# Attention at three scales: where the two small results are enlarged and added to X

**Trace summary.** One profiled execution on the slowest core, in us unless ns is written; L12 is line 12 of the kernel. 1 busy time (PEld: TensorE's weight loads), 2 busy tenths in 40 slices (PEclk: granted clock), 3 DMA queues, 4 the chain that ended last, 5 costly groups with the idle time before them and its releaser, 6 DMA issues. The chain is left out here.

```text
span 6467.1 us, 77508 instructions
## 1 busy us (share of the span) xinstructions
PE 5083.2 (79%) x22442; PEld 2639.5 (41%) x22442; DVE 4970.1 (77%) x6243; ACT 3277.4 (51%) x3626; POOL 4744.4 (73%) x2140
## 2 busy tenths in 40 slices
PE   3888888888874888888888866852559899898980
PEld 1343333333332333333333335311336566566650
DVE  5999999999996999999999984016465665655548
ACT  3555555555543555555555530001447677677760
POOL 3999999999994999999999970000337677676760
PEclk9999999999997999999999995875879999999995
DMA  3555555555552555555555540861569999999991
GB/s 124 202 198 201 199 200 203 203 202 199 203 176 97 200 202 205 202 200 200 200 199 204 203 147 22 343 239 27 97 123 186 179 173 186 164 185 185 184 185 52
DMA packets 1414964, 1148.54 MB, mean 178 GB/s; under 512 B 1211624, under 2 KB 1216832, under 8 KB 1406656
## 3 DMA queue, kind: packets, MB, share of 16 engines
q1 hardware_dynamic: 1414850, 1147.21, 62.3%
HBM read 812.29 MB, written 20.68 MB: 129 GB/s over the span
## 5 line engine op out<-in xcount | busy, mean ns | idle before, releaser
L617 POOL TENSOR_TENSOR l_state<-l_state,l_c_row 128x1024 f32<-128x1024 f32 x1024 | 2404.3, 2366 | 72.6 <-DVE l_state L577 69.0
L1389 POOL TENSOR_TENSOR l3s_el<-l3s_s_sb,l3s_eh 128x1024 f16<-128x1024 f32 (+2 forms) x584 | 1168.5, 2011 | 1217.1 <-ACT l3s_s_sb L1374 1205.7
L453 PE MATMUL l_y_ps<-l_state,ident 128*128 128x512 f32 x4096 | 1987.8, 611 | 49.0 <-POOL l_state L617 48.2
L577 DVE TENSOR_TENSOR_SCAN l_state<-l_decay,l_b_ps 128x1024 f32<-128x1024 f32 x704 | 1608.7, 2285 | 74.8 <-ACT l_decay L533 3.4
L1397 DVE TENSOR_SCALAR_CACHE_REDUCE l3s_s_sb<-l3s_s_ps 128x512 f32<-128x512 f32 (+1 forms) x1096 | 753.8, 689 | 621.9 <-PE l3s_s_ps L1333 603.2
L453 PEld LDWEIGHTS l_y_ps<-l_state,ident 128*128 128x128 f32 x4096 | 781.5, 195 | 870.2 <-issue 676.6
L1346 PE MATMUL l3s_o_ps<-l3s_vt,l3s_et 128*128 128x257 f16 x4368 | 879.5, 279 | 191.0 <-DMA l3s_et<-l3s_el 125.1
L1373 ACT ACTIVATE l3s_eh<-l3s_s_sb,l3s_shift 128x1024 f16<-128x1024 f32 (+2 forms) x584 | 634.5, 1087 | 535.4 <-DMA l3s_et<-l3s_el 423.0
L563 DVE TENSOR_TENSOR l_b_ps<-l_dtu,l_b_ps 128x1024 f32<-128x1024 f32 x704 | 850.4, 1208 | 30.2 <-PE l_b_ps L441 28.4
L441 PE MATMUL l_b_ps<-l_bc,mamba_pick 128*128 128x512 f32 x1408 | 575.1, 491 | 295.5 <-DVE l_state L577 285.6
L1348 PE MATMUL l3s_o_ps<-l3s_vt,l3s_et 128*128 128x129 f16 x4368 | 788.6, 224 | 0.0
(11 more groups left out here) (335 smaller groups left out, 5428.1 us busy)
## 6 DMA issues: line engine op xcount, KB each, us to landing
l_c_row<-l_c_rows SPq DMA_DIRECT2D x1024, 512.0 KB, 3.9
l_b_row<-l_c_rows SPq DMA_DIRECT2D x320, 512.0 KB, 4.9
l_ring_a<-in_L_conv_W SPq DMA_DIRECT2D x28, 1024.0 KB, 11.1
l2b_ring_b<-in_L_conv_W SPq DMA_DIRECT2D x26, 1024.0 KB, 11.3
l_xs<-X SPq DMA_DIRECT2D x64, 256.0 KB, 5.3
l_ring_a<-in_L_conv_W SPq DMA_DIRECT2D x14, 704.0 KB, 12.7
l2b_ring_b<-in_L_conv_W SPq DMA_DIRECT2D x13, 704.0 KB, 12.7
l_ring_a<-in_L_conv_W SPq DMA_DIRECT2D x14, 640.0 KB, 12.1
```

The lines of the kernel that those rows point to most:

```text
L453: last = nc.tensor.matmul(y_ps[:, half(h)], C["ident"][:, :], state[:, s % STATES, half(h)], start=False, stop=(s == S - 1))
L577: nc.vector.tensor_tensor_scan(state[:, s % STATES, :], by, add, 0.0, ALU.mult, ALU.add).then_inc(s_scan, 1)
L617: nc.gpsimd.tensor_tensor(state[:, s % STATES, :], state[:, s % STATES, :], c_row[:, s % C_ROWS, :], ALU.mult).then_inc(s_hc, 1)
L1389: nc.gpsimd.tensor_tensor(el[:, part, off:off + EXPW], s_sb[:, par, j * EXPW:(j + 1) * EXPW], eh[:, part, off:off + EXPW], ALU.subtract).t ...
```

**Timings so far.**

| quantity | value |
|---|---|
| time, median of 3 | 6466.08 us (6462.25 to 6472.54) |
| the profiled execution | 6468.96 us, span 6467.1 us |
| TensorE, VectorE, ScalarE, GpSimd busy over the span | 79%, 77%, 51%, 73% |
| 5600 to 5900 us, inside the full-size attention: TensorE, VectorE, ScalarE, GpSimd busy | 286.30, 175.74, 232.21, 226.57 us |
| DMA engines' busy share there, and what they moved | 0.99, 186 GB/s |
| 5000 to 5300 us, with the first slots of a batch: TensorE, VectorE busy; DMA share | 268.94, 185.67 us; 0.97 |
| 6290 to 6467 us, the tail: TensorE, VectorE busy; DMA share | 5.39, 137.26 us; 0.16 |

**Reference program.**

```python
def _attention(x):
    B, C, H, W = x.shape
    xf = x.reshape(B, C, H * W)
    scores = jnp.einsum('bcn,bcm->bnm', xf, xf)
    attn = jax.nn.softmax(scores, axis=-1)
    out = jnp.einsum('bnm,bcm->bcn', attn, xf)
    return out.reshape(B, C, H, W)

out = jnp.zeros_like(x)                      # x is _gn(x), group norm
for scale in (4, 2, 1):
    block = _avg_pool(x, scale)
    block = _attention(block)
    block = jax.image.resize(block, (B, C, H, W), method='bilinear')
    out = out + block
...
x = x + _L3_conv_ref(_gn(x))
```

**Patch.** The small results are written with a border of one pixel that repeats their ends (`keep`), and parked in DRAM with it. During the full-size attention the SyncE queue reads the rows that a band needs (4 and 2 image rows and one above and below, 104 KB and 36 KB for the 128 partitions), and VectorE enlarges them and adds them to X in bands of 512 pixels, one band in every four slots, in eight pieces that stand between the score copies of the first three slots of the four. The rows stretched in height lie in the PSUM bank that was free. VectorE's loop now has four slots a round, two before; the stage behind the attention is gone.

```diff
 def attend(nc, sem, tag, X, C, scale_g, bias_g):
 
     n2, n4 = PIX // 4, PIX // 16
-    kept = {2: nc.dram_tensor(f"{tag}_kept2", (P, B * n2), fp32, kind="Internal").ap(),
-            4: nc.dram_tensor(f"{tag}_kept4", (P, B * n4), fp32, kind="Internal").ap()}
+    size = {k: (N // k + 2) ** 2 for k in (2, 4)}
+    kept = {k: nc.dram_tensor(f"{tag}_kept{k}", (P, B, size[k]), fp32, kind="Internal").ap() for k in (2, 4)}
     with Memory(nc, tag + "p") as pm:
         pooled = {2: pm.sb("pool2", [P, B, n2]), 4: pm.sb("pool4", [P, B, n4])}
-        result = {2: pm.sb("out2", [P, B, n2]), 4: pm.sb("out4", [P, B, n4])}
+        result = {k: pm.sb(f"out{k}", [P, B, size[k]]) for k in (2, 4)}
         average(nc, sem, tag, X, pooled, scale_g, bias_g)
         for scale, n in ((4, n4), (2, n2)):
             attention(nc, sem, f"{tag}s{scale}", C, n, pooled[scale], None, result[scale])
-        move(nc, sem, tag + "keep", [(kept[k], result[k][:, :, :].rearrange("p b n -> p (b n)")) for k in (2, 4)])
-    attention(nc, sem, f"{tag}s1", C, PIX, None, (X, scale_g, bias_g), None)
-    with Memory(nc, tag + "q") as pm:
-        result = {2: pm.sb("out2", [P, B, n2]), 4: pm.sb("out4", [P, B, n4])}
-        move(nc, sem, tag + "back", [(result[k][:, :, :].rearrange("p b n -> p (b n)"), kept[k]) for k in (2, 4)])
-        for scale in (2, 4):
-            enlarge(nc, sem, f"{tag}e{scale}", X, result[scale], scale)
-def move(nc, sem, tag, pairs):
-    s = sem(f"{tag}_moved")
+        keep(nc, sem, tag, kept, result)
+    attention(nc, sem, f"{tag}s1", C, PIX, None, (X, scale_g, bias_g, kept), None)
+def keep(nc, sem, tag, kept, result):
+    s_side = sem(f"{tag}_sides_copied")
+    s_edge = sem(f"{tag}_ends_copied")
+    s_kept = sem(f"{tag}_small_kept")
     with nc.Block() as block:
+        @block.vector
+        def _(dve):
+            views = []
+            for k in (4, 2):
+                w = N // k
+                view = result[k][:, :, :].rearrange("p b (y x) -> p b y x", x=w + 2)
+                views.append((w, view))
+                for to, at in ((0, 1), (w + 1, w)):
+                    nc.vector.tensor_copy(view[:, :, 1:w + 1, to], view[:, :, 1:w + 1, at]).then_inc(s_side, 1)
+            for n, (w, view) in enumerate(views):
+                dve.wait_ge(s_side, 2 * n + 2)
+                for to, at in ((0, 1), (w + 1, w)):
+                    nc.vector.tensor_copy(view[:, :, to, :], view[:, :, at, :]).then_inc(s_edge, 1)
         @block.sync
         def _(sp):
-            for dst, src in pairs:
-                sp.dma_start(dst, src).then_inc(s, 16)
-            sp.wait_ge(s, 16 * len(pairs))
+            for n, k in enumerate((4, 2)):
+                sp.wait_ge(s_edge, 2 * n + 2)
+                sp.dma_start(kept[k], result[k][:, :, :]).then_inc(s_kept, 16)
+            sp.wait_ge(s_kept, 32)
...
@@ -1242,8 +1255,11 @@
     LEAD = min(4, QT)
     with Memory(nc, tag) as m:
         if full:
-            X, scale_g, bias_g = full
+            X, scale_g, bias_g, kept = full
             xn = m.sb("xn", [P, W])
+            W2, W4 = N // 2 + 2, N // 4 + 2
+            small2 = m.sb("small2", [P, 6, W2])
+            small4 = m.sb("small4", [P, 4, W4])
...
+        if full:
+            band_ps = m.ps("band_ps", [P, BANK])
+            tall2 = band_ps[:, 0:8 * W2].rearrange("p (y s x) -> p y s x", s=2, x=W2)
+            tall4 = band_ps[:, 8 * W2:8 * (W2 + W4)].rearrange("p (y s x) -> p y s x", s=4, x=W4)
...
-                nc.vector.tensor_copy(small_out[:, b, bass.ds(i * P, P)], t_ps[:, 0:P]).then_inc(s_x, 1)
+                w = {PIX // 4: N // 2, PIX // 16: N // 4}[n]
+                rows = P // w
+                to = small_out[:, b, bass.ds((i * rows + 1) * (w + 2) + 1, rows * (w + 2))]
+                nc.vector.tensor_copy(to.rearrange("p (y x) -> p y x", x=w + 2)[:, :, 0:w],
+                                      t_ps[:, 0:P].rearrange("p (y x) -> p y x", x=w)).then_inc(s_x, 1)
...
+        def dve_band(dve, b, k, piece):
+            g = b * (QT // 4) + k
+            rows = X[:, bass.ds(k * 4 * P + b * PIX, 4 * P)]
+            x2 = rows.rearrange("p (y x s) -> p y x s", x=N // 2, s=2)
+            x4 = rows.rearrange("p (y x s) -> p y x s", x=N // 4, s=4)
+            rows2, rows4 = (t.rearrange("p y s x -> p (y s) x") for t in (tall2, tall4))
+            w2, w4 = N // 2, N // 4
+            if piece == 0:
+                wait(dve, s_small, 32 * g + 32)
+                wait(dve, s_side2, 2 * g)
+                wait(dve, s_band, 4 * g)
+                for s in range(2):
+                    nc.vector.tensor_scalar(tall2[:, :, s, :], small2[:, 2 * s:2 * s + 4, :], 0.25, None,
+                                            ALU.mult).then_inc(s_part2, 1)
+            if piece == 1:
+                wait(dve, s_band, 4 * g)
+                for s, share in enumerate((0.375, 0.125, 0.125, 0.375)):
+                    at = s // 2 * 2
+                    nc.vector.tensor_scalar(tall4[:, :, s, :], small4[:, at:at + 2, :], share, None,
+                                            ALU.mult).then_inc(s_part4, 1)
+            if piece == 2:
+                wait(dve, s_part2, 2 * g + 2)
+                for s in range(2):
+                    nc.vector.scalar_tensor_tensor(tall2[:, :, s, :], small2[:, 1:5, :], 0.75, tall2[:, :, s, :],
+                                                   ALU.mult, ALU.add).then_inc(s_tall2, 1)
+            if piece == 3:
+                wait(dve, s_part4, 4 * g + 4)
+                for s, share in enumerate((0.625, 0.875, 0.875, 0.625)):
+                    nc.vector.scalar_tensor_tensor(tall4[:, :, s, :], small4[:, 1:3, :], share, tall4[:, :, s, :],
+                                                   ALU.mult, ALU.add).then_inc(s_tall4, 1)
+            if piece == 4:
+                wait(dve, s_tall2, 2 * g + 2)
+                for s in range(2):
+                    nc.vector.scalar_tensor_tensor(x2[:, :, :, s], rows2[:, :, 1:w2 + 1], 0.75, x2[:, :, :, s],
+                                                   ALU.mult, ALU.add).then_inc(s_mid2, 1)
+            if piece == 5:
+                wait(dve, s_mid2, 2 * g + 2)
+                for s in range(2):
+                    nc.vector.scalar_tensor_tensor(x2[:, :, :, s], rows2[:, :, 2 * s:2 * s + w2], 0.25, x2[:, :, :, s],
+                                                   ALU.mult, ALU.add).then_inc(s_side2, 1)
+            if piece == 6:
+                wait(dve, s_side2, 2 * g + 2)
+                wait(dve, s_tall4, 4 * g + 4)
+                for s, share in enumerate((0.625, 0.875, 0.875, 0.625)):
+                    nc.vector.scalar_tensor_tensor(x4[:, :, :, s], rows4[:, :, 1:w4 + 1], share, x4[:, :, :, s],
+                                                   ALU.mult, ALU.add).then_inc(s_mid4, 1)
+            if piece == 7:
+                wait(dve, s_mid4, 4 * g + 4)
+                for s, share in enumerate((0.375, 0.125, 0.125, 0.375)):
+                    at = s // 2 * 2
+                    nc.vector.scalar_tensor_tensor(x4[:, :, :, s], rows4[:, :, at:at + w4], share, x4[:, :, :, s],
+                                                   ALU.mult, ALU.add).then_inc(s_band, 1)
+        PIECE_AT = {(0, 2): 0, (0, 4): 1, (0, 6): 2, (1, 1): 3, (1, 3): 4, (1, 6): 5, (2, 2): 6, (2, 5): 7}
...
-        def dve_slot(dve, b, i, par):
+        def dve_slot(dve, b, i, par, j=0, k=0):
             now, done = (behind(b, i, par, k) for k in (0, 3))
             for kb in range(NB):
                 if done and kb == INVERSE_AT:
@@ -1477,12 +1566,27 @@
                     dve_shift(dve, *now)
                 if done and kb == OUT_AT:
                     dve_out(dve, *done)
+                if full and b < B and (j, kb) in PIECE_AT:
+                    dve_band(dve, b, k, PIECE_AT[j, kb])
                 if done and kb == UPDATE_AT:
+                    if full and j == 3:
+                        wait(dve, s_band, 4 * (b * (QT // 4) + k + 1))
                     dve_update(dve, *done)
             if isinstance(i, int) and b + 1 < B:
                 for blk in range(BLOCKS):
                     if blk * LEAD // BLOCKS == i:
                         stage(dve, b + 1, blk)
+        def dve_slots(dve):
+            for b in range(B):
+                for i in range(LEAD):
+                    dve_slot(dve, b, i, i % 2, i, 0)
+                if QT > LEAD:
+                    with dve.Fori(1, QT // 4) as k:
+                        for j in range(4):
+                            dve_slot(dve, b, 4 * k + j, j % 2, j, k)
+            for i in range(3):
+                dve_slot(dve, B, i, i % 2, i, 0)
...
+                def load_small(g):
+                    wait(sp, s_tall2, 2 * g)
+                    wait(sp, s_tall4, 4 * g)
+                    b, k = divmod(g, QT // 4)
+                    for tile, scale, rows in ((small2, 2, 4), (small4, 4, 2)):
+                        w = N // scale + 2
```

(18 more changed lines are left out.)

**Effect.** The kernel now needs 2.2% less time.

| | before | after |
|---|---|---|
| median | 6464.16 us (6460.87 to 6472.54, 4 runs) | 6325.02 us (6321.71 to 6331.28, 4 runs) |
| span of the profiled execution | 6467.1 us | 6319.9 us |
| VectorE busy in 300 us of the attention | 175.74 us (5600 to 5900) | 208.28 us (5206 to 5506) |

The ratio is 0.9783, with a 95% interval from 0.9768 to 0.9797: 139 us less, and by the interval 131 to 150 us. The profiled pair lies 147.2 us apart.

What follows compares the result with a forecast made beforehand. The prediction took VectorE alone to set the kernel's end; removing its 148.8 us gives 6317 us, and 60 us for batch starts, late exponentials and DMA transfers (17, 19, 24) make 6377 us, range 6335 to 6425.

Steps and rivals of the forecast that it cites:

- The tail: End of the kernel, VectorE alone between the attention's last addition and the store: 148.8 us, all removed, giving 6317.3 us.
- The work of a band: In the full-size attention: 24 VectorE operations a band, estimated at 5 to 6 us in pieces, most of it hidden.
- The heads of the batches: A batch's first slots, which also prepare the next batch: VectorE nearly full, about 5.5 us each, three batches, 17 us.
- The shift: In an attention slot, ahead of the exponentials: a piece just before it makes them late, 0.6 us a band, 19 us.
- The reads: In the attention loop, DMA engines 99% busy: 140 KB a band at 186 GB/s cost 0.75 us, 24 us in all.
- The way in which it could have ended slower: Attention's banks, shift and transposes give way to each piece in full: 192 us against 149 saved, 6509 us; chance 0.04.

**Why the prediction was wrong.**

The direction was right, the size of the gain was not: the kernel was predicted at 6377 us, no lower than 6335, and took 6325.0. The main cause of the measured outcome: VectorE's 148.8 us alone at the end became 195 us inside the full-size attention, and the attention, paced by a ring of exponentials, low parts and DMA transposes that VectorE is not in, took 1.6 us longer in the profiled pair (1537.6 to 1539.2 us from the first to the last of 128 slots). With the reads and all operations of the bands left out of the kernel after, the same stretch took 1541.9 us and the kernel 6322.9, so even this small price can't be told from nothing, where 60 us had been charged.

- The tail, the stage behind the attention that enlarged the small results. The prediction took its 148.8 us as removed. That held: the kernel before with its tail left out took 6316.9 us, 0.9767 of the time before.
- The work of a band, 512 pixels in every fourth slot. It was put at 5 to 6 us and measured 6.1 us, 195.1 us in 32 bands. In size this step was nearly right. That most of it would be hidden was right too.
- The heads of the batches. The prediction said that VectorE is nearly full where it prepares the next batch, and charged 17 us. This step failed. The three heads with such work, each up to the batch's sixth slot and from the last slot of the batch before it (from its own first slot in the first batch), took 280.7 us before, 281.2 after and 282.4 in the kernel after without the bands. VectorE wasn't nearly full there: it was busy 185.67 of 300 us in a stretch with such slots. One such slot of the kernel before (5149.5 to 5167.15 us) lasted 17.65 us with VectorE busy for 12.91: the preparation stands in a row at the slot's start and then VectorE waits for TensorE, 2.0 us ahead of one score copy and 0.5 to 0.6 us ahead of four others. Waits of that kind can take in the pieces; the sum of the heads shows no price.
- The shift. It is what VectorE computes last in a slot, from the maxima of the scores, and ScalarE's exponentials need it. The prediction charged 0.6 us a band, 19 us, since a piece just before the shift would make them late. This step failed too. Before the change the score copies ahead of the shift each had 0.5 to 0.7 us of waiting ahead of them; the piece of 0.5 to 0.8 us took the place of the waiting, and the shift was ready 0.5 us before ScalarE started, against 0.6 before. In the 104 slots away from the heads no exponential of the kernel after waited for its shift. A slot there took 11.326 us before and 11.336 after.
- The reads. The prediction priced 140 KB a band at the bandwidth of a stretch in which the DMA engines are 99% busy, 24 us. This step failed as well. With the small rows read once in place of once for every band the kernel took 6317.8 us, 7 us less than the kernel after, with overlapping intervals, and the 128 slots took 1539.8 us, no less than the 1539.2 with all reads. The busy share was no measure of a full queue: the transposes' queue pauses in every slot, for 0.9 to 1.0 us in one place and 1.3 us in another, and the reads ran in a pause. The Trainium skill, "Perfetto Trace Analysis", Identifying the Most-Contended Engine, says that with 16 DMA engines occupancy misleads and that one must find which resource of the DMA binds; this case agrees: the share stood at 0.99 before and 1.02 after, with 186 and 188 GB/s moved (1.01 and 185 without any read or piece), and the reads had no price in time that shows.
- The way in which it could have ended slower. The prediction said 6509 us if the attention gave way to the pieces in full. Such a price can be had, and it is a matter of where the work stands: with the 24 operations of a band in one row of about 6 us before a shift, the kernel took 6508.7 us; that this meets the 6509 is chance, as there a late shift, a wait of 4.1 us of TensorE for VectorE's output and a slower clock after it came together. With the row just behind a shift it took 6490.7 us. In pieces of 0.5 to 1.3 us between score copies, the same operations took 6325.0 us. With each operation issued twice in its place, 195 us of work more, it took 6370.5 us: away from the heads the shifts were late in every slot with 4.0 or 5.1 us of pieces and in none with 3.0, where the kernel before had waited for scores 3.6 to 4.2 us a slot.

What wasn't settled is most of 8 us: the kernel after stands that much above the kernel before without its tail in the medians. The copies of the borders account for 2.0 us of it (10.3 us from the last small result to the attention's first instruction on VectorE, 8.4 before). The 128 slots account for none: 1541.0 us without the tail, 1539.2 after. The rest is of the size of what the profiled runs differ by ahead of the attention, where the code is the same: its first instruction stood at 4707.6 us in the kernel before and at 4701.5 in that kernel without its tail.

The Trainium skill, "Perfetto Trace Analysis", Optimization Strategy, says that where a kernel has regimes bound by different engines, interleaving them can gain. This is such a case: a stretch in which only VectorE works, put into one in which it was idle four tenths of the time (busy 175.74 of 300 us). The pieces have to be spread, as the kernels with them in one row show (6508.7 and 6490.7 us).

**What to carry to other kernels.**

Work moved into a pipeline costs what it does to the dates by which other engines need this one's results. Read the chain of work that ended last in that stage first; if the engine isn't in it, take its idle time ahead of each instruction as the room, cut the work into pieces near that size, and keep what a slot gets in sum below the slot's idle time: cut so, 195 us had no price that shows, and in one row 166 to 184 of them came back. Look also at the engine that waits for this one: with TensorE busy 286 of 300 us, what it stood for a late result wasn't made good. A busy share of 0.99 on the DMA engines doesn't price one more small transfer; the pauses of the queue do.

**What the runs showed of the hardware.**

VectorE's additions of the bands to X read one operand from PSUM and one from SBUF, and their times are narrow: the kernel after shows 375 to 453 ns for the 128 operations of L1516, 368 to 439 for those of L1510, and GpSimd was at work during 231 of these 256. The preparation of a batch on the same engine, with two operands in SBUF, took 682 to 2646 ns for one form (L1331); where no GpSimd instruction ran beside it, 682 to 702. One of the long ones on the timeline of the kernel after, VectorE:

```profile
5151.70 0.69 DVE L1339 TENSOR_TENSOR l3s_xl<-l3s_xn,l3s_xh 128x512 f16<-128x512 f32 x1
5152.52 2.40 DVE L1331 TENSOR_TENSOR l3s_xn<-X,scale_g 128x512 f32<-128x512 f32 x1
```

and GpSimd in the same view:

```profile
5152.11 2.26 POOL L1418 TENSOR_TENSOR l3s_el<-l3s_s_sb,l3s_eh 128x1024 f16<-128x1024 f32 x1 [4.61 <-ACT l3s_s_sb L1403]
```

The long one ended 0.55 us after GpSimd's instruction did; in the kernel before the same thing took 2.40 us at the same place. The Trainium skill, "GPSIMD Engine Reference", Specifications, says that GpSimd's way to SBUF is shared with VectorE and contended by VectorE's instructions with two SBUF inputs. The trace agrees for this pair, 2.40 us for 0.69, while those additions never took over 453 ns. That may be why the bands were cheap in place; no run here moved the bands' rows out of PSUM.

With the pieces of a band in one late row, TensorE paused for 4.1 us, until 5316.58 us. Its granted clock was 0.95 on average from 5314 to 5318 us and 0.62 from 5318 to 5322, and between 5318 and 5321 it stood at 0.50, the lower of its two levels (1.2 of 2.4 GHz); from 5322 it was 1.00 again, TensorE having been busy since its return. With the pieces spread it was 1.00 over 300 us. The Trainium skill, "TensorE: Matmul & The Clock Gate", What's actually happening, says that the slow state is the default and activity releases it; the trace agrees with that order, low behind the pause and full again behind the work. A late VectorE is thus paid for a second time on TensorE, by the estimate (1 - 0.62) of 4 us, 1.5 us.
